# Routed group's centring, norm and down projection one step earlier, and the input activations ahead of the output's squares, in a two-direction scan pass

**Trace summary.** One profiled execution on the slowest core, in us unless ns is written; L12 is line 12 of the kernel. 1 busy time (PEld: TensorE's weight loads), 2 busy tenths in 40 slices (PEclk: granted clock), 3 DMA queues, 4 the chain that ended last, 5 costly groups with the idle time before them and its releaser, 6 DMA issues. The chain is left out here.

```text
span 921.6 us, 11702 instructions
## 1 busy us (share of the span) xinstructions
PE 706.9 (77%) x3712; PEld 515.4 (56%) x3712; DVE 575.1 (62%) x1001; ACT 399.5 (43%) x884; POOL 393.3 (43%) x311
## 2 busy tenths in 40 slices
PE   7878788577367989887999577777877897885755
PEld 6555456355236878786888434444545564553433
DVE  3157859769789522522122487899698879889430
ACT  1548366176132224322246364645645463744110
POOL 0035755765485321313003144653367434834603
PEclk9899989798676799999899888989978997997787
DMA  9469865445396469779678527163445335462212
GB/s 344 121 194 343 260 178 129 116 133 131 87 259 171 133 202 287 241 249 304 189 236 267 148 58 186 38 166 84 111 123 163 94 101 138 127 154 58 65 37 66
DMA packets 74492, 149.54 MB, mean 162 GB/s; under 512 B 11396, under 2 KB 36096, under 8 KB 73664
## 3 DMA queue, kind: packets, MB, share of 16 engines
q1 hardware_dynamic: 69600, 141.57, 52.8%
q0 software_dynamic: 4832, 7.24, 2.5%
HBM read 128.04 MB, written 20.69 MB: 161 GB/s over the span
## 5 line engine op out<-in xcount | busy, mean ns | idle before, releaser
L1721 PE MATMUL PS<-PR,CM 128*128 128x304 f32 (+1 forms) x672 | 165.1, 429 | 87.3 <-POOL PR L822 56.6
L822 POOL TENSOR_TENSOR PR<-ST,V 128x608 f32<-128x608 f32 x96 | 142.3, 1482 | 168.3 <-DVE ST L1354 147.3
L1721 PEld LDWEIGHTS PS<-PR,CM 128*128 128x128 f32 (+1 forms) x672 | 96.3, 193 | 141.1 <-POOL PR L822 73.8
L1050 ACT ACTIVATE HID<-PS,WX 128x128 f32<-128x128 f32 x204 | 56.8, 374 | 134.4 <-PE PS L1721 134.3
L735 POOL TENSOR_TENSOR dA<-dA,aP 128x607 f32<-128x607 f32 x48 | 70.7, 1474 | 72.2 <-ACT aP L1018 68.2
L1721 PE MATMUL PS<-WX,HID 128*128 128x192 f32 x408 | 79.0, 344 | 8.2 <-DVE XT L1544 7.2
L750 POOL DMA_DIRECT2D outs_d<-xp x34 | 19.0, 559 | 144.6 <-DVE xp L1551 144.6
L1551 DVE TENSOR_TENSOR xp<-PS,WXB 128x192 f32<-128x192 f32 x34 | 12.2, 358 | 103.0 <-PE PS L1721 96.9
L1721 PEld LDWEIGHTS PS<-WX,HID 128*128 128x128 f32 x408 | 69.1, 197 | 12.8 <-ACT HID L1050 5.4
L1332 DVE TENSOR_TENSOR_SCAN ST<-dA,PS 128x608 f32<-128x608 f32 x48 | 67.8, 1412 | 2.5 <-POOL dA L735 1.8
L741 POOL TENSOR_TENSOR PR<-PR,ST 128x608 f32<-128x608 f32 x32 | 47.1, 1472 | 43.5 <-DVE ST L1332 43.4
(11 more groups left out here) (371 smaller groups left out, 1433.1 us busy)
## 6 DMA issues: line engine op xcount, KB each, us to landing
dA<-rows_d SPq DMA_DIRECT2D x80, 304.0 KB, 5.3
BB<-rows_d SPq DMA_DIRECT2D x80, 304.0 KB, 5.9
WX<-ex_m SPq DMA_DIRECT2D x34, 576.0 KB, 4.3
WX<-ex_m SPq DMA_DIRECT2D x34, 387.0 KB, 3.6
slots_d<-WXR SPq DMA_DIRECT2D x16, 480.0 KB, 6.7
WXR<-ex_r SPq DMA_DIRECT2D x34, 192.0 KB, 4.4
HID<-rows_d SPq DMA_DIRECT2D x16, 304.0 KB, 8.5
WX<-rows_d SPq DMA_DIRECT2D x16, 304.0 KB, 9.0
```

Source lines behind the costliest of these rows:

```text
L822: nc.gpsimd.tensor_tensor(PRq[:, c % 2], STq[:, c % 2], C2[c // HSTEPS].unsqueeze(1).broadcast_to([128, QB, T]), ALU.mult).then_inc(q_prod ...
L1050: last = nc.scalar.activation(HX[:, p, f, :], PS[:, wide_bank(b, h), j * 128:(j + 1) * 128], ACT.Gelu, bias=WX[:, p, FFN + f:FFN + f + 1])
L1721: return nc.tensor.matmul(out, lhsT, rhs, start=first, stop=last)
```

**Starting point.**

- median of 3 runs: 924.39 us (915.4 to 929.18)
- profiled execution, its own time: 923.45 us
- its span: 921.6 us
- mean granted TensorE clock: 0.879
- TensorE matmul busy: 706.9 us (77%)
- VectorE busy: 575.1 us (62%)
- ScalarE busy: 399.5 us (43%)
- GpSimd busy: 393.3 us (43%)

**Computes.**

```python
h = h + ffn_routed(_layernorm(h))            # residual of the routed experts
h = h + L1_attn(_layernorm(h))               # this norm, and down_W below
h = h + L1_ffn(_layernorm(h))

def L1_attn(x):
    h = x @ down_W + down_b                  # 192 -> 96
    fwd = _ln(_mamba(h, f_...), f_ln_g, f_ln_b)
    bwd = _ln(_mamba(h[:, ::-1], b_...), b_ln_g, b_ln_b)
    return (fwd + bwd[:, ::-1]) @ up_W + up_b

def _mamba(x, ...):
    xs, z = split(x @ in_W)
    u = silu(causal_conv(xs) + conv_b)       # 4 taps
    dt, B, C = split(u @ xproj_W);  dt = softplus(dt @ dt_W + dt_b)
    h_t = exp(dt_t * A) * h_t-1 + dt_t * u_t * B_t      # 192 x 16 states
    y_t = sum_n(h_t * C_t) + u_t * D
    return (y * silu(z)) @ out_W
```

**Patch.** In part A everything of `nxt` from the turn of its expert rows (`back`) on is done one step sooner: `back` in step 7 ahead of the up projection, the routed residual and centring in step 8 (the centring ahead of the mean of `tail`), the squares, the variance and the down projection in step 10, and the root on ScalarE in step 11 of part A where it was in step 0 of part B. In step 2 of part A the input activations of the backward direction go ahead of the squares of the previous group's backward output.

```diff
--- before.py
+++ after.py
@@ -1112,12 +1112,12 @@
                     if g is not None:
                         decay_ahead(g, 0, n + AHEAD)
                     if n == 2:
-                        if tail is not None:
-                            output(tail, 1)
                         if g is not None:
                             if tail is not None:
                                 act.wait_ge(y_gated.sem, y_gated.after(tail, 2))
                             inputs(g, 1)
+                        if tail is not None:
+                            output(tail, 1)
                     if n == 3 and tail is not None:
                         output_root(tail, 1)
                     if g is not None:
@@ -1133,11 +1133,14 @@
                         act.wait_ge(out_free.sem, out_free.after(mix, 1))
                         nc.scalar.activation(Or[0:DR, :], Q.Hr[:, 0:HALF], ACT.Copy)
                         nc.scalar.activation(Or[DR:128, :], Q.Hr[:, HALF:T], ACT.Copy).then_inc(rest_copied.sem, 1)
-                    if n == 10 and tail is not None:
-                        squares(Q, tail, 0)
+                    if n == 10:
+                        if nxt is not None:
+                            centred_squares(nxt)
+                        if tail is not None:
+                            squares(Q, tail, 0)
                     if n == 11:
                         if nxt is not None:
-                            centred_squares(nxt)
+                            rstd(L, nxt, L_BANK)
                         if tail is not None:
                             rstd(Q, tail, Q_BANK)
                     if nxt == 0 and n in IN_PART_A:
@@ -1149,8 +1152,6 @@
                         decay_ahead(g, 1, n + AHEAD)
                     elif nxt is not None and n + AHEAD >= QSTEPS:
                         q_decay(nxt, 0, n + AHEAD - QSTEPS)
-                    if nxt is not None and n == 0:
-                        rstd(L, nxt, L_BANK)
                     if nxt is not None and n == 1:
                         act.wait_ge(L.ln_x.sem, L.ln_x.after(nxt, 1))
                         nc.scalar.activation(hb(0), seqs(BOTT), ACT.Identity, bias=cm("down_b", p=BN)).then_inc(bott_ready.sem, 1)
@@ -1661,11 +1662,10 @@
                             if mix is not None:
                                 dve.wait_ge(rest_copied.sem, rest_copied.after(mix, 1))
                             output_residual(tail)
-                    if n == 9:
-                        if nxt is not None:
-                            expert_residual(nxt)
-                        if tail is not None:
-                            centre(Q, Q, tail, 0, Q_BANK)
+                    if n == 8 and nxt is not None:
+                        expert_residual(nxt)
+                    if n == 9 and tail is not None:
+                        centre(Q, Q, tail, 0, Q_BANK)
                     if n == 11 and mix is not None and tail is None:
                         add_mixture_rest(mix)
                     if nxt == 0 and n in IN_PART_A:
@@ -2175,6 +2175,15 @@
                             replicate_b(g, 1, 0)
                     if mix is not None and 0 < n <= MIX_PARTS:
                         mixture(mix, n - 1)
+                    if n == 7 and nxt is not None:
+                        if g is not None:
+                            pe.wait_ge(dt_raw.sem, dt_raw.after(g, 2))
+                            pe.wait_ge(c_copied.sem, c_copied.after(g, 3))
+                        pe.wait_ge(mixed.sem, mixed.after(nxt, TILES))
+                        if nxt == 0:
+                            pe.wait_ge(gelu_ready.sem, gelu_ready.after(HALF_BLOCKS, 0))
+                            pe.wait_ge(xtok_copied.sem, xtok_copied.after(GROUPS, 0))
+                        back(M, nxt, L_BANK, X_BANK)
                     if n == 7 and tail is not None:
                         if mix is not None:
                             pe.wait_ge(main_mixed.sem, main_mixed.after(mix, 1))
@@ -2186,26 +2195,18 @@
                         last.then_inc(up_proj.sem, 1)
                     if n == 8:
                         if nxt is not None:
-                            if g is not None:
-                                pe.wait_ge(dt_raw.sem, dt_raw.after(g, 2))
-                                pe.wait_ge(c_copied.sem, c_copied.after(g, 3))
-                            pe.wait_ge(mixed.sem, mixed.after(nxt, TILES))
-                            if nxt == 0:
-                                pe.wait_ge(gelu_ready.sem, gelu_ready.after(HALF_BLOCKS, 0))
-                                pe.wait_ge(xtok_copied.sem, xtok_copied.after(GROUPS, 0))
-                            back(M, nxt, L_BANK, X_BANK)
+                            expert_centre(nxt)
                         if tail is not None:
                             pe.wait_ge(Q.residual.sem, Q.residual.after(tail, 1))
                             mean(Q, Q, tail, 0, Q_BANK)
-                    if n == 9 and nxt is not None:
-                        expert_centre(nxt)
-                    if n == 10 and tail is not None:
-                        variance(Q, tail, 0, Q_BANK)
-                    if n == 11 and nxt is not None:
-                        variance(L, nxt, 0, L_BANK)
-                        if nxt == 0:
-                            pe.wait_ge(up_bias_ready, 1)
-                        project_down(nxt)
+                    if n == 10:
+                        if nxt is not None:
+                            variance(L, nxt, 0, L_BANK)
+                            if nxt == 0:
+                                pe.wait_ge(up_bias_ready, 1)
+                            project_down(nxt)
+                        if tail is not None:
+                            variance(Q, tail, 0, Q_BANK)
                     if mix is not None and n >= REST_FROM:
                         mixture_rest(mix, n - REST_FROM)
                     if nxt == 0 and n in IN_PART_A:
```

**After the run.** Slower: a run takes 0.96% more time than it did.

The changed kernel took 929.91 us (median of 20 runs, 925.26 to 938.64), the kernel before 923.53 us in the same rounds (median of 20, 915.4 to 929.18). The ratio is 1.0096, 95% interval 1.007 to 1.0123: about 1% slower, clear of the noise, and less than 2%. The profiled execution took 935.55 us (span 933.7 us), 5.6 us above its median, so its differences are read by stretches and not by the whole span.

A forecast was written before the change was run, and what follows sets the result against it. VectorE was taken to bound the second pass; waits of -3.3 - 2.0 + 2.6 + 3.5 gave about +1 us on 924.4, so 925.5 us was predicted, range 917 to 932.

The forecast's parts named there:

- the turn in the first group: VectorE's 5.47 us wait for the routed group's root and down projection falls to about 2 us, giving about 3.3 us.
- the turn in the next two: At the turn of direction in the second and third groups, the earlier routed work gives about 1 us each.
- the later mean: Step 8: the output norm's mean runs behind four centring products on TensorE; VectorE waits about 1.3 us in two groups.
- the stall in step 2: TensorE's variance product waits some 3.2 us longer; step 7 gets later, 1.5 us in two groups, 0.5 in one before.
- a stall in program order, not only a late operand: Step 2: TensorE's variance product, in order, waits 0.67 us for ScalarE's squares, some 3.2 us longer behind the inputs.
- The strongest other way: TensorE's step 2 stall passes whole into GpSimd's products and step sizes; with the later mean, 3 us in three groups: about 933 us.

**Why the prediction was wrong.**

The forecast was about +1 us; the kernel is about 1% slower (ratio 1.0096, some 9 us; 6.4 us between the medians, 923.53 and 929.91). The measured time lies inside the stated range of 917 to 932 us, but that range was set by the 14 us between three runs, and not by the sum. The sum was built from four terms: the turn in the first group (-3.3 us), the turn in the next two (-2.0), the later mean (+2.6) and the stall in step 2 (+3.5).

**The main cause.** In step 2 of part A, ScalarE now makes the squares of the previous group's backward output behind the input activations. TensorE, in its own order, stands before the variance product of these squares, with all later sums behind it, and runs those sums at a lower clock afterwards. The two swapped calls alone, in the kernel before, took 935.12 us (ratio 1.0174, 1.0142 to 1.0206); with the squares put back first in the changed kernel it took 918.60 us (ratio 0.9973, 0.9937 to 1.001). So this order on ScalarE costs some 11 us in the changed kernel (1.0096 against 0.9973).

**The failed step: the size of that stall.** The forecast had seen it, and had said that TensorE would wait 3.2 us longer in step 2, that VectorE's step 7 would come later by 1.5 us in each of two groups and by 0.5 us in the one before: 3.5 us in all. The profile after has 3.18, 5.93 and 5.23 us more from step 1 to step 7 in the second to fourth group, 14.3 us (in an execution 5.6 us slower than the median). The third group shows three things that were missing. First, TensorE's wait grew by 4.4 us and not by 3.2, from 0.67 to 5.06 us: its variance product starts 9.93 us behind VectorE's gated output and not 5.54, as 3.2 us of table load and inputs go first and the decay ahead of them started about 1 us later too. Next, none of it was absorbed: in step 7 VectorE already waited 1.98 us for TensorE's mixture products, so TensorE had no slack there, and the 4.39 us were passed on whole. The fourth group, where VectorE had waited 1.99 us at the same place, lost 5.23 us. To halve the stall was an assumption that no row bore out. Last, 1.54 us more came behind the wait, by the clock. The second group was different. In the kernel before, VectorE waits there for ScalarE only (1.48 and 0.59 us), and with the two calls alone swapped a stall of 3.05 us, with the clock at 1.00 behind it, cost the stretch nothing (16.81 us against 17.19). In the changed kernel the stall was 5.38 us, the clock behind it 0.50, and the stretch lost 3.18 us.

**The clock, which was not thought of.** In the third group, behind a wait of 5 us, TensorE's granted clock was 0.54 of full speed in the stretch from 712 to 717 us, that is for the most part the lower of its two levels (1.2 GHz where 2.4 is full), and four matmuls took 2.23 us that take 1.19. In the kernel before, the stretch from 712 to 717 us had 1.00. With 16 idle matmuls in the wait, the stretch behind it ran at 1.00, and the changed kernel took 926.53 us, ratio 1.0036 (1.0004 to 1.0067) where it had 1.0096. By these ratios over half of the net loss hung on the clock, though their intervals nearly touch. The Trainium skill, "TensorE: Matmul & The Clock Gate", section "What's actually happening", says that "the default state is throttled, and activity releases the throttle"; the filled wait agrees, with 1.00 against 0.54.

**Right: a stall in program order, not only a late operand.** With ScalarE's order left and the variance product alone moved from step 2 to step 3 on TensorE, the ratio was 1.0055 (1.0014 to 1.0095), which overlaps 1.007 to 1.0123 a little, and TensorE's wait in the third group fell from 5.06 to 2.71 us. The same page of the Trainium skill, "TensorE: Matmul & The Clock Gate", section "Step-by-step: what each phase is for", says that matmuls stay in program order and only weight loads are pulled ahead; the trace of the changed kernel agrees, with GpSimd waiting 5.70 us for a sum behind the variance product, whose own operand had been ready over 5 us before it ran.

**Right: the turn in the first group.** At the turn of direction VectorE waits for the routed group's root and down projection, which now come one step sooner. That was to give about 3.3 us, from a wait of 5.47 us down to about 2. The wait is 1.79 us, and the stretch is 3.68 us shorter.

**Right in sum, smaller than they look: the turn in two groups against the later mean.** The same turn was to give 1 us in each of two later groups, and the output norm's mean, now behind the routed group's centring products on TensorE, to cost 1.3 us in each. The wait for the mean was 2.64 and 1.15 us; the whole stretch over both moved by +1.27 and -0.19 us. With the squares first and the mean put back first as well, the kernel took 919.62 us against 918.60, no difference beyond the noise: the wait for the mean went, and 1.08 and 2.47 us of wait came at the turn of the second group. So the order of these two on TensorE decides where VectorE waits, with no measurable effect on the total.

**The strongest other way.** The prediction named a slower end of 933 us, in which the stall passes whole into three groups at 3 us each. It is nearer to the trace than the forecast, and was set aside without a row that showed slack. Its sizes were not right either: the three groups lost 3.18, 5.93 and 5.23 us, part of it by the clock, and the second group could absorb a stall of 3.05 us. That 933 lies near the measured 929.91 us is partly luck, as larger losses stood against the 3.68 us won in the first group.

**Open.** It is not settled whether the routed group's part is a gain by itself: with the squares first the interval, 0.9937 to 1.001, just holds 1, though the first group's stretch is 3.4 to 3.9 us shorter in every kernel that has it. The part seems worth more with the inputs first (1.0096 against 1.0174) than without; in the traces the stretches don't show why. The idle matmuls were not tried in the kernel before, so their effect without the stall is not known.

**What to carry to other kernels.**

Before an operation of one engine is put ahead of another, look at who waits in program order for the one that is put back: TensorE's wait of 0.67 us before the squares' product was the warning that the two were already in step. Ask next whether that engine is the one that a later wait ends on; where it was, 4.4 us were passed on whole, and where it was not, a stall of 3.05 us cost nothing. And price a stall of TensorE with the matmuls behind it at the lower clock (here 1.54 us more in one group), not with its length alone.

**What the runs showed of the hardware that was not expected.**

Forty-eight more matmuls that add zero, 16 in each of three waits of TensorE, made a kernel faster (1.0036 against 1.0096): the granted clock behind the wait was 1.00 where it had been 0.54 in the third group. The length of the wait alone did not tell what followed. In the changed kernel, waits of 5.38 and 5.06 us were followed by a variance product of 1.33 us where it otherwise took 0.75, and one of 4.49 us by 0.89. With the inputs first alone, waits of 4.73 and 3.82 us were followed by 1.33, and one of 3.05 us by 0.75.
